# A fused attention and gate kernel: the maxima joined by a reduction, one subtraction handed to the tensor engine, and VectorE's queue reordered

### Which function is being tuned?

```python
def _L0_attn_ref(X, Wq, Wk, Wv, Wpost):
    Q = (X @ Wq).reshape(n, s, NUM_HEADS, KEY_WIDTH)
    K = (X @ Wk).reshape(n, s, NUM_HEADS, KEY_WIDTH)
    V = (X @ Wv).reshape(n, s, NUM_HEADS, VALUE_WIDTH)
    raw_attn = jnp.einsum('bshe,bthe->bsth', Q, K * inv_sqrt_d)
    attn = jax.nn.softmax(raw_attn, axis=2)
    A = jnp.einsum('bsth,bthe->bshe', attn, V).reshape(n, s, NUM_HEADS * VALUE_WIDTH)
    A = jax.nn.gelu(A, approximate=False)
    return X + A @ Wpost

def _L0_ffn_ref(x, weight, bias):
    xq, xs = _mx_quantize(x2)      # blocks of 32, FP6 grid
    wq, ws = _mx_quantize(w2)
    return (xq * xs) @ (wq * ws).T + bias

xn = _layernorm(x)
s = _L0_attn_ref(xn, ...)
g = _silu(_L0_ffn_ref(xn, ...))
x = x + s * g
```

### What does the change do?

Four things are changed. `join_maxima` gathers the maxima of the four pairs with a `tensor_reduce` over an axis of one element where it had a `tensor_copy`. In even steps, and in the last step, tile 3 leaves VectorE's list: its maximum is subtracted by two more matmuls on TensorE, and the rows of maxima are loaded in these steps too; by `swapped`, the exponential of tile 3 then comes ahead of that of tile 2. The subtraction of the key halves (`subtract_keys`) moves, for most pairs, from behind `join_maxima` to the front of round 1 of the even step, ahead of the subtraction of tile 2. In odd steps `gate_argument` and the second part of the quantisation move from ahead of `reduce_pair` to behind it.

```diff
--- before.py
+++ after.py
@@ -112,13 +112,14 @@
 
 
 
-    BY_VECTOR = ((0, 1, 2, 3, 4, 5, 6, 7), (0, 2, 4, 6))
+    BY_VECTOR = ((0, 1, 2, 4, 5, 6, 7), (0, 2, 4, 6))
 
     def by_vector(s, j):
         return s > 0 and j in BY_VECTOR[s % 2 if s < NS - 1 else 0]
 
     def row_loads_until(s):
         return 32 * sum(not all(by_vector(e, j) for j in range(KT)) for e in range(1, s + 1))
+
 
     def swapped(s, r):
         return by_vector(s, 2 * r) and not by_vector(s, 2 * r + 1)
@@ -1239,7 +1240,7 @@
                 if plain > 0:
                     last = v.tensor_reduce(joined[:, :, 0:plain], half_maxes[:, :, 0:plain, :], AX.X, ALU.max)
                 if plain < QT:
-                    last = v.tensor_copy(joined[:, :, plain:QT], half_maxes[:, :, plain:QT, 0])
+                    last = v.tensor_reduce(joined[:, :, plain:QT], half_maxes[:, :, plain:QT, 0:1], AX.X, ALU.max)
                 last.then_inc(maxima_ready, 1)
 
             def turn_squares(s):
@@ -1315,17 +1316,19 @@
                     at = paired(s, r)
                     if half == 1 and r == 3:
                         quantise_tile(n, 3)
+                    if (half, r) == (0, 1) and 0 < n < NP - 1:
+                        subtract_keys(n + 1)
                     if by_vector(s, 2 * r):
                         subtract_maxima(s, 2 * r)
-                    if half == 1 and r == 1 and n > 0:
-                        gate_argument(n - 1)
-                    if half == 1 and r == 2:
-                        quantise_tile(n, 1)
                     if s == 0:
                         reduce_peaks(*fills(r)[1])
                         reduce_copied(r, *fills(r)[0])
                     elif at is not None:
                         reduce_pair(*at)
+                    if half == 1 and r == 1 and n > 0:
+                        gate_argument(n - 1)
+                    if half == 1 and r == 2:
+                        quantise_tile(n, 1)
                     if by_vector(s, 2 * r + 1):
                         subtract_maxima(s, 2 * r + 1)
                     if r == (1 if s > 0 else 2) and s + 1 < NS:
@@ -1335,7 +1338,7 @@
                     turns_x = n % HP == HP - 2 and later < B
                     if s == 0:
                         reduce_peaks(*fills(r)[2])
-                    if (half, r) == ((0, 3) if n == 0 else (0, 1)) and n + 1 < NP:
+                    if (s, r) == (0, 3):
                         subtract_keys(n + 1)
                     if half == 0 and among(s, r):
                         low(among(s, r))
```

### What did one profiled run look like?

How to read it: one execution, slowest core, us unless ns; L and a number is a source line. 1 busy time by engine, 2 the same in 40 slices (tenths; PEclk the granted TensorE clock), 3 DMA queues, 4 the chain that set the end, 5 groups by cost and what they waited for, 6 DMA issues and landing times.

```text
span 1514.8 us, 26689 instructions
## 1 busy us (share of the span) xinstructions
PE 1338.2 (88%) x9630; PEld 751.1 (50%) x9630; DVE 1188.6 (78%) x2248; ACT 1019.5 (67%) x1319; POOL 1202.2 (79%) x567
## 2 busy tenths in 40 slices
PE   8989888989888888988998888888898889989798
PEld 4444444445444444544454444445454444554378
DVE  7788778887788778787888878887888878788534
ACT  5667776667667767666667777666766766667483
POOL 4788778887888888887888878888888888888746
PEclk9999999999999999999999999999999999999999
DMA  2011111111111111111111111111111111110474
GB/s 75 30 51 38 52 57 52 59 58 30 58 52 56 41 58 51 52 51 39 56 59 52 37 58 51 58 39 58 51 38 52 44 25 44 45 45 24 155 235 138
DMA packets 110527, 88.05 MB, mean 58 GB/s; under 512 B 70398, under 2 KB 84478, under 8 KB 110396
## 3 DMA queue, kind: packets, MB, share of 16 engines
q1 hardware_dynamic: 110396, 86.35, 18.7%
HBM read 70.06 MB, written 16.25 MB: 57 GB/s over the span
## 4 chain that ended last, share of the span: by engine, by line
PE 40%; DVE 30%; ACT 12%; issue 10%; POOL 4%; DVEq 0%; POOLq 0%; ACTq 0%
DVE probs L1269 14%; PE acc L707 11%; DVE att L1220 11%; PE scores L612 10%; ACT probs L920 5%; ACT att L906 4%; POOL prob_sum L1076 4%; PE extra L505 4%; PE peaks L595 4%; PE scores L787 3%; PE peaks L573 3%; PE extra L493 2%; ACT raw L896 1%; PE scores L619 1%; PE extra L534 1%
## 5 line engine op out<-in xcount | busy, mean ns | idle before, releaser
L1076 POOL TENSOR_TENSOR prob_sum<-prob_sum,probs 128x1024 f32<-128x1024 f32 x384 | 915.5, 2384 | 174.1 <-ACT probs L920 140.7
L1269 DVE TENSOR_TENSOR probs<-scores,max_rep 128x1024 f32<-128x1024 f32 x380 | 464.2, 1222 | 150.0 <-PE scores L612 111.0
L920 ACT ACTIVATE probs<-probs 128x1024 f32<-128x1024 f32 x380 | 402.8, 1060 | 224.0 <-DVE probs L1269 223.9
L707 PE MATMUL acc<-probs,vals 128*64 128x512 f32 x2048 | 496.4, 606 | 0.0
L1220 DVE CUSTOM_DVE_ANT_0 att<-peaks,att 128x512 f32<-128x512 f32 x492 | 319.1, 686 | 63.4 <-PE peaks L573 61.9
L906 ACT ACTIVATE att<-peaks 128x1024 f32<-128x1024 f32 x246 | 251.4, 1022 | 65.2 <-PE peaks L595 63.6
L612 PE MATMUL scores<-q_hi,k_hi 64*128 64x512 f32 x1024 | 264.8, 407 | 7.3 <-DVE probs L1269 7.3
L612 PE MATMUL scores<-q_hi,k_lo 64*128 64x512 f32 x1024 | 261.6, 404 | 0.0
L612 PE MATMUL scores<-q_lo,k_hi 64*128 64x512 f32 x1024 | 260.8, 403 | 0.0
L707 PEld LDWEIGHTS acc<-probs,vals 128*64 128x64 f32 x2048 | 129.1, 138 | 217.7 <-issue 212.1
L920 ACT ACTIVATE probs<-scores 128x1024 f32<-128x1024 f32 x132 | 135.2, 1024 | 131.6 <-PE scores L619 131.5
(11 more groups left out here) (186 smaller groups left out, 1613.1 us busy)
## 6 DMA issues: line engine op xcount, KB each, us to landing
max_rep<-max_scratch SPq DMA_DIRECT2D x63, 512.0 KB, 4.1
inv_sum<-inv_scratch SPq DMA_DIRECT2D x128, 128.0 KB, 2.9
att_scratch<-att SPq DMA_DIRECT2D x48, 256.0 KB, 2.1
probs<-att_scratch SPq DMA_DIRECT2D x8, 512.0 KB, 4.7
max_scratch<-turned SPq DMA_DIRECT2D x252, 1.0 KB
split_back<-att_scratch SPq DMA_DIRECT2D x6, 512.0 KB, 4.9
sums<-sum_scratch SPq DMA_DIRECT2D x128, 8.0 KB, 2.1
out_dram<-xn SPq DMA_DIRECT2D x7, 256.0 KB, 2.2
```

Source lines behind the costliest of these rows:

```text
L707: last = mm(acc[own[h], :], vals[(s // 2) % 2][:, j, own[h]], probs[j][:, h, :], start=(k == 0), stop=(k == KT - 1), tile_position=col[h])
L920: sa.activation(probs[j][:, :, :], src[:, :, :], ACT.Exp, scale=DH ** -0.5).then_inc(probs_ready, 1)
L1076: gp.tensor_tensor(prob_sum[s % 2][:, :, :], before[:, :, :], probs[order(s)[j]][:, :, :], ALU.add).then_inc(probs_summed, 1)
L1269: v.tensor_tensor(probs[j][:, :, :], scores[j % 2][:, :, :], max_rep[s % 2][:, :, :], ALU.subtract).then_inc(subtracted, 1)
```

### What were the times without the change?

| | before |
|---|---|
| time, median of 3 | 1518.03 us |
| the profiled execution: time, span | 1516.6 us, 1514.8 us |
| granted TensorE clock, mean | 0.973 |
| TensorE matmul busy | 1338.2 us (88%) |
| VectorE busy | 1188.6 us (78%) |
| GpSimd busy | 1202.2 us (79%) |
| ScalarE busy | 1019.5 us (67%) |
| chain that ended last, shares | PE 40%, DVE 30%, ACT 12%, issue 10%, POOL 4% |

### What happened to the run time?

Run time went down by 4.5%.

The changed kernel takes 1449.49 us (median of 4 runs, 1443.77 to 1452.25) against 1517.88 us before: a ratio of 0.9547, 95% interval 0.9514 to 0.9579, 68 us less. The profiled execution took 1451.65 us, its span is 1449.8 us.

The account below looks back on a forecast made before the run. No engine was full; VectorE's queue, ahead of pair maxima and subtractions, was taken to hold up TensorE for part of the steps. Gains of 45 and 21 us less 17 us on TensorE: 1518 - 49 = 1469, say 1470 us, range 1440 to 1502.

Parts of the forecast that it names:

- The copy waits and the reduction does not: In the join of 8 maxima, the copy (1262 ns median) waits, the reduction (166) should not: 62 us of VectorE's time.
- The copy's share on the path: In odd steps the chain of waits runs through the joining copy: 31 x 1.0 us counted as gained.
- The deferred quantisation: In odd steps, 0.89 us of quantisation ahead of the pair maximum is only deferred, so half counts: 31 x 0.45 us.
- The even steps: 2.2 us leave VectorE, but the chain passes through ScalarE and GpSimd too, so three tenths count: 21 us.
- TensorE's price for the tile: TensorE gains 32 tiles of row products, 0.54 us each: 17 us set against the savings.
- The other side, slower if TensorE paces the steps: If TensorE's queue paces the steps, VectorE's savings become idle time and row products add 17 us: 1535 us; slower 0.10.
- The three pairs that end a batch: In these pairs the earlier key difference must also wait for a projection of its own round; no time given.

### Why was the prediction right in its direction and range, and wrong in its steps?

The forecast was 1470 us with a range of 1440 to 1502, and the kernel takes 1449.5: faster, as forecast, by 68 instead of 48 us. That it lies in the range is in part luck: a term of 25 us was left out, and one of 14 us came to nothing. The main cause is the one line in the join. Before, the copy of 8 numbers waited for whatever add GpSimd had under way: 62 of 62 copies ended 24 to 35 ns after an add, up to 1.76 us after they began, while the reduction of the same 8 numbers takes 0.15 us beside the same adds. With the copy in the changed kernel again, the 27 copies that met no add took 0.17 us and the 35 that met one ended 25 to 33 ns after it. With the reduction alone put into the kernel before, its time fell from 1517 to 1459.6 us; with the copy put back alone, the changed kernel rose from 1449.5 to 1487.2.

- **The copy waits and the reduction does not: right.** VectorE lost 62 us in the joins, as reckoned (72.1 to 9.7 us busy). The Trainium skill, "Advanced Engine Details and Errata", section VectorE Performance Modes, says that VectorE's second SBUF port is shared with GpSimd, so that their instructions block one another when VectorE uses both ports, and lists copies among the operations that can and `tensor_reduce` among those that cannot. The trace agrees in every one of the 62 cases; that the copy ran in such a mode is not itself shown by a record.
- **The copy's share on the path: near in size, by a mean that does not hold.** The forecast multiplied 31 odd steps by 1.0 us, from the mean over odd and even steps, and got 31 us. In odd steps alone the copy took 1.7 us, in even steps mostly 0.65, and only the odd ones held up TensorE for the pair maximum. With the line in the join alone changed, 1.5 us left VectorE's queue in an odd step, but TensorE's wait for the maximum fell by 0.9 us a step, 28.7 us in all (62.4 to 33.7), as VectorE then stood about 0.5 us for ScalarE's part of the quantisation. So 31 us came near 28.7 by two errors that offset each other.
- **TensorE's clock: left out.** Before, TensorE's clock fell to the lower of its two levels (1.2 instead of 2.4 GHz) 19 times between 60 and 1340 us, each time within 1.6 us of the end of an idle stretch of 2.0 to 2.5 us; 16 of these stretches were the odd step's wait for the pair maximum. With the line in the join alone changed, the time at the lower level fell from 82 to 31 us of the whole span and the same 9630 matmuls took 1313.5 instead of 1338.2 us: 24.7 of the 57.8 us of span. The shortened wait came with nearly as much again in faster matmuls.
- **The deferred quantisation: wrong.** The forecast counted 14 us for it (half of 0.89 us in 31 steps). With that part put back alone the changed kernel took 1451.9 against 1449.5 us, no difference. TensorE's wait for the maximum was 28.8 us shorter for it, but the quantisation's end, which frees a bank for the next projection, came later, and TensorE waited 19.2 us there, and 4.8 us for the gate's addition.
- **The even steps: the sum near, the reason wrong.** The forecast took 21 us for VectorE's saving there less 17 us for TensorE, 4 us net; the two even-step parts together are worth about 5 us (1454.7 to 1449.5, with intervals that overlap), and that is luck. What TensorE missed in the even step was the difference of the keys: about 1.1 us idle in some 27 steps. Moving it ahead in all pairs but the three that end a batch, with all eight subtractions left on VectorE, took the kernel from 1454.7 to 1430.1 us. With the tile handed over as well, and the difference moved in those three pairs too, it is back at 1449.5; those three pairs are 15.1 us longer in it, and the profiled spans differ by 15.9.
- **TensorE's price for the tile: right in the matmuls, not in the time.** 17 us were reckoned, and the row products took 21.3 us more. But the 23 ordinary pairs (without the batch ends, the pairs ahead of them, the first and the last two) take 953.7 us in the changed kernel and 949.3 with the tile back on VectorE: 0.2 us a pair, where 0.54 was reckoned. TensorE's busy time in them is 4.4 us more (893.9 against 889.5) and its idle time the same (59.8). And with the key difference in its old place in both, handing over the tile made them 6.8 us shorter (968.0 to 961.1), and the kernel took 1451.6 instead of 1454.7 us. The forecast booked a price in full that was mostly not paid.
- **The other side, slower if TensorE paces the steps:** it did not come. TensorE's idle time fell from 176.6 to 115.8 us, which is 60.8 of the 65.0 us of span.
- **The three pairs that end a batch: as said, and dear.** The forecast named them and put no time on them. The key difference, moved ahead, waits there for its projection (VectorE stands 4.0 us) and then meets an add, and TensorE stands idle for some 4.65 us ahead of the difference matmul, where it was 1.4 us before; near each of the three the clock fell to its lower level. The three pairs take 139.8 us together; with the key difference behind the join again and nothing else changed they take 128.1, and with the tile back on VectorE as well 124.7. So the move lost 11.6 us there and gained 7.4 in the 23 ordinary pairs, and that run as a whole took the same time (1451.6 against 1449.5). VectorE's wait in these pairs and the length of the key difference (ns min/median/max) in the changed kernel:

```profile
DVE early_diff L1214 <- ACT k_hi L883: 12.1, 3, 4.0
```

```profile
L1214 DVE TENSOR_TENSOR early_diff<-k_hi x24: 650/652/2458, 50.8 to 1022.6; 128x512 fp32r<-128x512 f32 x24
```

### What carries over to other kernels?

A tiny instruction whose duration varies tenfold, as the copy's did (0.17 to 2.25 us), may be waiting inside itself, and here no wait in the profile named its releaser: lay its end beside the ends of the other engines' instructions, then write the same work as an operation that doesn't wait. Average such a duration only over the places where it holds something up. When a queue is reordered, look for what each moved instruction releases (here a bank, or an operand of the next matmul), and try each part of a bundle by itself: of the four parts here the reduction gave most of the gain, the deferred quantisation nothing, the tile little beside the moved key difference, and that move, beside the tile, gained in ordinary pairs and lost as much again in three where its input came late. When two kernels take the same time, compare them stretch by stretch: a gain and a loss can hide in the sum.

### What did the runs show of the hardware?

- VectorE's subtraction of two SBUF operands (the key difference) waits for GpSimd's add as the copy does, but ends later: 547 to 555 ns after the add's end in all 30 cases where an add was under way when the join alone was changed to the reduction, with a total of up to 1.32 us, against 0.65 to 0.69 us in the runs and places where it met no add at its start. Behind a copy it took 0.68 us each time, as the copy had waited for the same add. The Trainium skill, "GPSIMD Engine Reference", section Specifications, names VectorE instructions with two SBUF inputs beside those in a two-port mode as those that contend with GpSimd; the trace agrees, with these numbers.
- The subtraction that reads its scores from PSUM and one operand from SBUF took 1222 ns in the mean before and 1221 after, though adds of GpSimd ran beside it for about nine tenths of that time.
- Before the change, idle stretches of TensorE of 2.0 to 2.5 us were followed by a fall of the clock in 19 cases between 60 and 1340 us, and passed without one in nine others.
